# A graph layer on eight cores: item groups 7 to 12 prepared 2 to 12 tiles further ahead, and the three finishes of VectorE put behind its last low part

## The chip, the cores and the metric

The kernel runs on all 8 cores of one Trainium2 chip. Each core computes 1,250 of the 10,000 rows of the result. The time is device microseconds of the slowest core; a lower one is better. Profile and trace below are of one execution, and where no core is named they are those of core 4, which was the slowest.

## The reference, cut to what matters

```python
h_user = maximum(layernorm(x), 0)                # x: 10000 x 128
h = item_feat @ W_item.T + b_item                # 10000 x 128
b = h_user @ W_user.T + b_user
return x + relu(adj @ h + b)                     # adj: 10000 x 10000, fp32
```

Nearly all of the work is `adj @ h`: 400 MB of fp32 are read once, 50 MB by each core.

## The kernel before, in words

**The big product.** A core holds its slice of `adj` transposed: 10,000 items by 1,250 users. The items are cut into 78 tiles of 128 (and a tail of 16, handled apart). For each tile the 128 x 1,250 block is loaded, and three PSUM tensors `sums0`, `sums1`, `sums2` (512, 512 and 226 users wide, called banks) collect the product with the tile's 128 x 128 block of `h`. To keep fp32 accuracy each operand is split in a high part (rounded to the fp32r format) and a low part (the rest), and three products are summed: high by high, high by low, low by high.

**Pieces.** The unit of work is a piece (`PIECES`, L36 to L47). Pieces 0 to 71 are one tile each with all three banks. The last six tiles are cut by bank instead: pieces 72 to 74 are two tiles each of bank 0, 75 to 77 two tiles each of bank 1, and 78 to 80 three, two and one tile of bank 2. Pieces 0 to 5 and from 60 on are loaded one by one, the others two by two (`LOADS`).

**Each engine runs a list written out by hand.**
- SyncE (`load_pieces`, L311) issues the load of a piece into `a_ring`, a ring of 12 slots, when VectorE has finished the piece that held the slot. `raw_window` lowers the number of pieces that may be under way from 12 to 6 at the end. All DMAs, the item loads (`load_items`, L305) and the output (L334) go through this one queue.
- ScalarE (`high_piece`, L345) writes the high part to `high_ring`, 8 slots.
- VectorE (`low_piece`, L418) writes the low part to `low_ring`, 6 slots.
- TensorE (`multiply_high`, L510, and `multiply_low`, L525) does the three products of a piece in its order. Of the last three pieces it does the low products at the very end (L588).

**The item groups.** `h` itself is made on the way, six tiles at a time: 13 groups (0 to 12), of which group g holds tiles 6g to 6g+5. For each group SyncE loads 384 KB (L308), TensorE multiplies by `W_item` (`multiply_items`, L500), VectorE adds the bias (`add_bias`, L407, `h_sum`), ScalarE makes the high part (`high_h`, L342) and VectorE the low part (`low_h`, L414). From group 3 on the four places in the lists are given by leads in tiles: the load stands before the load of piece 6g-10 (`LOAD_BEFORE`), the product before piece 6g-9 (`H_BEFORE`), the bias after the low part of piece 6g-8 (`BIAS_AFTER`), the two splits after piece 6g-5 (`H_AFTER`). `h_high` and `h_low` have three slots, `h_sum` and the PSUM tensor `h_ps` two.

**The end.** `finish_bank` (L426) takes the maximum with 0 of a bank, adds `x` and writes `xo`; SyncE then stores these columns. The finish of bank 0 stands in VectorE's list after the low part of piece 75, those of banks 1 and 2 behind the last low part.

Of the kernel before, what the change touches and what calls it, by code (L numbers as in the profile page):

```python
# [24 lines left out]
USERS = N_USER // CORES  # L25
# [3 lines left out]
BANKS = len(WIDTHS)  # L29
# [1 line left out]
END_TILES = 6  # L31

END_CUTS = ((2, 2, 2), (2, 2, 2), (3, 2, 1))
UNIT = -(-USERS // 16) * 16

Piece = namedtuple("Piece", "tiles banks")  # L36
PIECES = []
for tile_ in range(TILES - END_TILES):
    PIECES.append(Piece((tile_,), tuple(range(BANKS))))
LAST_PIECE = []  # L40
# [20 lines left out]
GROUPS = len(GROUP_SIZES)  # L61
GROUP_TILE = [sum(GROUP_SIZES[:g]) for g in range(GROUPS)]
# [1 line left out]
GROUP_OF = [g for g, size in enumerate(GROUP_SIZES) for _ in range(size)]  # L64
GROUP_COLS = END_TILES * HID
LOAD_LEAD, H_LEAD, BIAS_LEAD, SPLIT_LEAD = 10, 9, 8, 5
ITEM_SLOTS, SUM_SLOTS, H_SLOTS = 4, 2, 3

def piece_before(g, tiles):

    return next(i for i, piece in enumerate(PIECES) if GROUP_TILE[g] - tiles in piece.tiles)

# [37 lines left out]
assert sum(GROUP_SIZES) == TILES and GROUP_TILE[-1] == TILES - END_TILES  # L114
assert all(piece_cols_ <= UNIT for piece_cols_ in (n * w for cuts, w in zip(END_CUTS, WIDTHS) for n in cuts))
assert len(END_CUTS[-1]) < min(HIGH_UNITS, LOW_UNITS + 1)
# [33 lines left out]
def raw_at(i):  # L150

    first = LOADS[LOAD_OF[i]][0]
    return first % A_UNITS * UNIT + sum(piece_cols(PIECES[k]) for k in range(first, i))

# [21 lines left out]
def build(nc, adj_blocks, adj_tail, x_rows, item_groups, first_cols, later_cols, out):  # L176
    ctx = ExitStack()
    with ctx:
# [6 lines left out]

        a_ring = sb("a_ring", [P, A_UNITS * UNIT])
        high_ring = sb("high_ring", [P, HIGH_UNITS * UNIT], F32R)
# [47 lines left out]
        piece_used = sem("piece_used")  # L235
# [36 lines left out]
        def group(tensor, slots, g):  # L272

            at = g % slots * GROUP_COLS
            return tensor[:, at:at + GROUP_SIZES[g] * HID]
# [61 lines left out]
        @block.scalar  # L337
        def _(act):
            def high_h(g):

                act.wait_ge(h_summed, g + 1)
                nc.scalar.activation(group(h_high, H_SLOTS, g), group(h_sum, SUM_SLOTS, g),  # L342
                                     ACT.Copy).then_inc(h_high_done, 1)

            def high_piece(i):  # L345
                act.wait_ge(a_in[LOAD_OF[i] % A_UNITS], (LOAD_OF[i] // A_UNITS + 1) * 16)
                if pieces_before(i, HIGH_UNITS):
                    act.wait_ge(piece_used, pieces_before(i, HIGH_UNITS))
                nc.scalar.activation(ring(high_ring, HIGH_UNITS, i), raw(i),  # L349
                                     ACT.Copy).then_inc(high_done, 1)  # L350


            act.wait_ge(eps_set, 1)
            nc.scalar.activation(std[:, 0:1], eps[:, :], ACT.Sqrt)
            high_h(0)
            for i in range(N_PIECES):
                high_piece(i)
                if i in X_COPY:
                    r = X_COPY.index(i)
                    act.wait_ge(x_t_done, r + 1)  # L360
                    nc.scalar.activation(xo[:, round_cols(r)], x_t_out(r), ACT.Copy).then_inc(x_t_copied, 1)
                if i == STATS_AFTER:
                    act.wait_ge(moments_done, 1)
                    nc.scalar.activation(std[:, :], mean_var[:, :, 1], ACT.Sqrt, bias=eps[:, 0:1]).then_inc(std_done, 1)
                for g in range(1, GROUPS):
                    if H_AFTER[g] == i:
                        high_h(g)
                if i in TAIL_HIGH:

                    act.wait_ge(tail_in, 16)  # L370
                    act.wait_ge(constants_set, 1)
                    p = STACK[2 * TAIL_HIGH.index(i)]
                    nc.scalar.activation(tail_moving[p:p + TAIL, :], tail_raw[:, :],  # L373
                                         ACT.Copy).then_inc(tail_high_done, 1)
                if i == TAIL_LOW[1]:

                    act.wait_ge(tail_low_done, 1)
                    nc.scalar.activation(tail_moving[STACK[3]:STACK[3] + TAIL, :],
                                         tail_moving[STACK[1]:STACK[1] + TAIL, :].bitcast(F32),
                                         ACT.Copy).then_inc(tail_stacked, 1)  # L380
                if i == TAIL_WEIGHTS:
                    act.wait_ge(tail_summed, 1)
                    nc.scalar.activation(tail_weights[:, :], tail_sum[:, :], ACT.Copy).then_inc(tail_weights_high, 1)
                if 0 <= i - RELU_FIRST < XG:

                    g = i - RELU_FIRST
                    if g == 0:
                        act.wait_ge(shift_done, 1)
                        act.wait_ge(x_t_done, ROUNDS)
                    rows = xr[:, g * HID:(g + 1) * HID]  # L390
                    nc.scalar.activation(rows, rows, ACT.Relu, bias=shift[:, g:g + 1],  # L391
                                         scale=rstd[:, g:g + 1]).then_inc(normal_done, 1)
                if i in USER_COPY:
                    r = USER_COPY.index(i)
                    cols = round_cols(r)
                    act.wait_ge(normal_t_done, r + 1)
                    nc.scalar.activation(user_t[:, cols], aux[:, 0:cols.stop - cols.start],
                                         ACT.Copy).then_inc(user_done, 1)

        @block.vector  # L400
        def _(dve):
# [9 lines left out]

            def low_h(g):
                dve.wait_ge(h_high_done, g + 1)
                nc.vector.tensor_tensor(group(h_low, H_SLOTS, g), group(h_sum, SUM_SLOTS, g),  # L414
                                        group(h_high, H_SLOTS, g).bitcast(F32),
                                        ALU.subtract).then_inc(h_low_done, 1)
# [9 lines left out]
            def finish_bank(b):  # L426

                dve.wait_ge(piece_used, LAST_PIECE[b] + 1)
                dve.wait_ge(x_t_copied, ROUNDS)
                cols = slice(BANK_AT[b], BANK_AT[b] + WIDTHS[b])  # L430
                nc.vector.scalar_tensor_tensor(out=xo[:, cols], in0=sums[b][:, 0:WIDTHS[b]], scalar=0.0,  # L431
                                               in1=xo[:, cols], op0=ALU.max,
                                               op1=ALU.add).then_inc(bank_finished, 1)
# [16 lines left out]
            for i in range(N_PIECES):  # L450
                low_piece(i)
                if i == STATS_AFTER:
                    dve.wait_ge(std_done, 1)
                    nc.vector.reciprocal(rstd[:, :], std[:, :]).then_inc(rstd_done, 1)

                    dve.wait_ge(rstd_done, 1)
                    nc.vector.scalar_tensor_tensor(out=shift[:, :], in0=mean_var[:, :, 0], scalar=-1.0, in1=rstd[:, :],
                                                   op0=ALU.mult, op1=ALU.mult).then_inc(shift_done, 1)
                for g in range(1, GROUPS):
                    if BIAS_AFTER[g] == i:  # L460
                        add_bias(g)
                for g in range(1, GROUPS):
                    if H_AFTER[g] == i:
                        low_h(g)
                if i == TAIL_SUM:
                    dve.wait_ge(later_in, 16)
                    dve.wait_ge(tail_multiplied, 1)
                    nc.vector.tensor_tensor(tail_sum[:, :], tail_out, b_tail, ALU.add).then_inc(tail_summed, 1)
                if i == TAIL_WEIGHTS:

                    dve.wait_ge(tail_weights_high, 1)
                    nc.vector.scalar_tensor_tensor(out=tail_weights[:, :], in0=tail_weights[:, :].bitcast(F32),
                                                   scalar=mask[:, 0:1], in1=tail_sum[:, :], op0=ALU.mult,
                                                   op1=ALU.add).then_inc(tail_weights_done, 1)
                if i == TAIL_LOW[0]:
                    dve.wait_ge(tail_high_done, 1)
                    nc.vector.tensor_tensor(tail_moving[STACK[1]:STACK[1] + TAIL, :], tail_raw[:, :],  # L477
                                            tail_moving[0:TAIL, :].bitcast(F32),
                                            ALU.subtract).then_inc(tail_low_done, 1)
                for b in range(BANKS - 2):  # L480
                    if LAST_PIECE[b] + 1 == i:
                        finish_bank(b)
            for b in range(BANKS - 2, BANKS):
                finish_bank(b)

        @block.tensor
# [159 lines left out]
```

## Time and profile before

| | |
|---|---|
| median of 3 runs | 183.60 us (183.26 to 184.22) |
| the profiled execution's own time | 183.43 us |
| its span on core 4, first to last instruction | 181.7 us |
| spans of the eight cores | 180.0 to 181.7 us |
| busy in the span | TensorE 168.0 us, VectorE 141.0 us, ScalarE 116.4 us |
| moved by DMA | 56.89 MB, mean 313 GB/s |

The span runs from the first to the last instruction of the core; the time of the execution holds 1.73 us more. Busy time of TensorE is that of its matmuls, which overlap a little, so what it waits for is read from the idle time ahead of an instruction. In the timeline rows `[0.41 <-ACT high_ring L349]` means that the engine sat idle for 0.41 us, and what ended it.

### The profile page before, as it was taken

The numbers are of one execution on the slowest core, as the hardware profiler recorded it, in microseconds if no ns is written. First come the engines' busy times: TensorE is split into PE (matmuls) and PEld (weight loads), VectorE is DVE, ScalarE is ACT, GpSimd is POOL, SyncE is SP. The second block draws the span as 40 slices with busy tenths as digits, with TensorE's granted clock in tenths as the row PEclk, the third lists the DMA queues.
The fourth block names the chain that finished last, engine by engine and source line by source line (L and its number), as shares of the span: only waits on it lengthen the run. The fifth ranks groups of instructions, "written<-read, shape, count | busy, mean of one in ns | idle before, by whom it ended". The sixth has DMA issues, their size and how long they took to land.

```text
span 181.7 us, 2434 instructions; the slowest of 8 cores (180.0 to 181.7 us)
## 1 busy us (share of the span) xinstructions
PE 168.0 (92%) x904; PEld 140.5 (77%) x904; DVE 141.0 (78%) x138; ACT 116.4 (64%) x117; POOL 0.7 (0%) x6
## 2 busy tenths in 40 slices
PE   6945999899899999999979999996999999999992
PEld 4824888688688888788868888884888888888882
DVE  2393698789588696695799896973987989987891
ACT  3174544887895784596677566735568858757840
POOL 1000000000000000000000000000000000000000
PEclk9999699999999999999999999999999999999999
DMA  6999999999999999999999999999999999999822
GB/s 191 248 280 334 333 341 328 325 357 341 332 341 321 356 321 327 365 333 326 327 337 341 323 363 328 331 334 353 325 323 333 335 332 331 325 323 326 261 88 83
DMA packets 10411, 56.89 MB, mean 313 GB/s; under 512 B 1168, under 2 KB 1680, under 8 KB 6944
## 3 DMA queue, kind: packets, MB, share of 16 engines
q1 hardware_dynamic: 10400, 56.74, 94.3%
q8 instruction: 7, 0.11, 0.2%
q14 instruction: 4, 0.03, 0.1%
HBM read 56.10 MB, written 0.64 MB: 312 GB/s over the span
## 4 chain that ended last, share of the span: by engine, by line
DMA 50%; PE 29%; DVE 7%; SPq 5%; issue 4%; ACT 3%; DVEq 0%
DMA a_ring<-adj_blocks 50%; PE sums L507 27%; DVE low_ring L422 5%; ACT high_ring L349 3%; SPq L318 3%; PE h_ps L500 2%; SPq L308 1%; DVE h_sum L407 1%; DVE tail_moving L477 1%; SPq L330 1%; DVE h_low L414 0%; SPq L328 0%; SPq L321 0%; DVE xo L431 0%; SPq L320 0%
## 5 line engine op out<-in xcount | busy, mean ns | idle before, releaser
L422 DVE TENSOR_TENSOR low_ring<-a_ring,high_ring 128x1250 fp32r<-128x1250 f32 (+3 forms) x81 | 111.6, 1408 | 27.8 <-ACT high_ring L349 27.3
L349 ACT ACTIVATE high_ring<-a_ring 128x1250 fp32r<-128x1250 f32 (+3 forms) x81 | 95.5, 1206 | 50.2 <-DMA a_ring<-adj_blocks 49.3
L507 PE MATMUL sums<-high_ring,h_high 128*128 128x512 f32 (+1 forms) x234 | 60.8, 366 | 6.7 <-ACT high_ring L349 6.7
L507 PE MATMUL sums<-low_ring,h_high 128*128 128x512 f32 (+1 forms) x234 | 59.2, 361 | 2.0 <-DVE low_ring L422 1.8
L507 PE MATMUL sums<-high_ring,h_low 128*128 128x512 f32 (+1 forms) x234 | 58.7, 357 | 0.0
L507 PEld LDWEIGHTS sums<-high_ring,h_high 128*128 128x128 f32 x234 | 38.5, 189 | 15.3 <-issue 9.6
L507 PEld LDWEIGHTS sums<-low_ring,h_high 128*128 128x128 f32 x234 | 38.5, 191 | 11.2 <-DVE low_ring L422 4.3
L507 PEld LDWEIGHTS sums<-high_ring,h_low 128*128 128x128 f32 x234 | 38.6, 191 | 7.1
L500 PE MATMUL h_ps<-first,item_ring 128*128 128x128 f32 x144 | 18.6, 280 | 0.0
L500 PEld LDWEIGHTS h_ps<-first,item_ring 128*128 128x128 f32 x144 | 17.6, 197 | 0.6
L407 DVE TENSOR_TENSOR h_sum<-h_ps,first 128x768 f32<-128x768 f32 x13 | 12.4, 953 | 6.3 <-PE h_ps L500 6.2
L342 ACT ACTIVATE h_high<-h_sum 128x768 fp32r<-128x768 f32 x13 | 10.8, 830 | 6.9 <-DVE h_sum L407 6.9
L414 DVE TENSOR_TENSOR h_low<-h_sum,h_high 128x768 fp32r<-128x768 f32 x13 | 12.4, 950 | 0.9 <-ACT h_high L342 0.9
L543 PE MATMUL sums<-tail_moving 128*128 128x512 f32 x15 | 5.7, 527 | 1.6 <-DVE tail_moving L437 1.6
L543 PEld LDWEIGHTS sums<-tail_moving 128*128 128x128 f32 x15 | 3.5, 254 | 2.2 <-DVE tail_moving L437 1.6
L391 ACT ACTIVATE xr<-xr,shift,rstd 128x128 f32<-128x128 f32 x10 | 4.8, 478 | 0.0
L431 DVE SCALAR_TENSOR_TENSOR xo<-sums,xo 128x512 f32<-128x512 f32 (+1 forms) x3 | 1.8, 590 | 1.7 <-PE sums L507 1.7
L582 PE MATMUL sums<-user_t,later 128*128 128x512 f32 (+1 forms) x6 | 2.6, 515 | 0.0
L373 ACT ACTIVATE tail_moving<-tail_raw 16x1250 fp32r<-16x1250 f32 x2 | 2.5, 1243 | 0.0
L444 DVE BATCH_NORM_STATS2 stats<-xr 128x6 f32<-128x128 f32 x10 | 2.0, 277 | 0.0
L537 PE MATMUL aux<-ident,xr 128*128 128x128 f32 x12 | 2.0, 272 | 0.0
L500 PEld LDWEIGHTS h_ps<-first 128*128 128x128 f32 x12 | 1.6, 208 | 0.4 <-DMA first<-first_cols 0.4
(32 smaller groups left out, 19.6 us busy)
## 6 DMA issues: line engine op xcount, KB each, us to landing
a_ring<-adj_blocks SPq DMA_DIRECT2D x27, 1250.0 KB, 21.1
a_ring<-adj_blocks SPq DMA_DIRECT2D x18, 625.0 KB, 10.0
item_ring<-item_groups SPq DMA_DIRECT2D x12, 384.0 KB, 21.7
a_ring<-adj_blocks SPq DMA_DIRECT2D x6, 512.0 KB, 7.3
xr<-x_rows SPq DMA_DIRECT2D x1, 640.0 KB, 6.2
first<-first_cols SPq DMA_DIRECT2D x1, 512.0 KB, 3.8
out<-xo SPq DMA_DIRECT2D x2, 256.0 KB, 2.4
a_ring<-adj_blocks SPq DMA_DIRECT2D x1, 339.0 KB, 5.0
```

The source lines that it names most:

```text
L318: sp.dma_start(a_ring[:, at:at + cols], source).then_inc(a_in[load % A_UNITS], 16)
L342: nc.scalar.activation(group(h_high, H_SLOTS, g), group(h_sum, SUM_SLOTS, g), ACT.Copy).then_inc(h_high_done, 1)
L349: nc.scalar.activation(ring(high_ring, HIGH_UNITS, i), raw(i), ACT.Copy).then_inc(high_done, 1)
L373: nc.scalar.activation(tail_moving[p:p + TAIL, :], tail_raw[:, :], ACT.Copy).then_inc(tail_high_done, 1)
L391: nc.scalar.activation(rows, rows, ACT.Relu, bias=shift[:, g:g + 1], scale=rstd[:, g:g + 1]).then_inc(normal_done, 1)
L407: nc.vector.tensor_tensor(group(h_sum, SUM_SLOTS, g).rearrange("p (t h) -> p t h", t=n), h_ps[g % 2][:, 0:n * HID].rearrange("p (t h) -> p ...
L414: nc.vector.tensor_tensor(group(h_low, H_SLOTS, g), group(h_sum, SUM_SLOTS, g), group(h_high, H_SLOTS, g).bitcast(F32), ALU.subtract).then ...
L422: nc.vector.tensor_tensor(ring(low_ring, LOW_UNITS, i), raw(i), ring(high_ring, HIGH_UNITS, i).bitcast(F32), ALU.subtract).then_inc(low_do ...
L500: last = nc.tensor.matmul(h_ps[g % 2][:, cols], items[:, cols], w_item, start=True, stop=True)
L507: return nc.tensor.matmul(sums[b][:, 0:WIDTHS[b]], weights[:, at:at + HID], moving[:, lo:hi], start=start, stop=stop)
L543: nc.tensor.matmul(to[:, 0:WIDTHS[0]], tail_moving[:, 0:P], tail_moving[:, 0:WIDTHS[0]], start=True, stop=True)
L582: nc.tensor.matmul(sums[b][:, 0:WIDTHS[b]], w_user, user_t[:, BANK_AT[b]:BANK_AT[b] + WIDTHS[b]], start=False, stop=False)
```

## The change

Four edits. `EARLIER[g]` is 0 for groups up to 6 and 2, 4, 6, 8, 10 and 12 tiles for groups 7 to 12. All four places of a group in the lists move ahead by it, so groups follow each other every four tiles instead of every six from group 7 on. `H_SLOTS` is 5 instead of 3, and the two splits now wait, from group 5 on, until the slot's old group has been used. The pitch of a slot in the three rings, `UNIT`, goes from 1,264 to 1,254 columns. And the finish of bank 0 moves behind the last low part, ahead of the other two.

```diff
-UNIT = -(-USERS // 16) * 16
+UNIT = USERS + 4
...
-ITEM_SLOTS, SUM_SLOTS, H_SLOTS = 4, 2, 3
+ITEM_SLOTS, SUM_SLOTS, H_SLOTS = 4, 2, 5
+EARLIER = [2 * max(g - 6, 0) for g in range(GROUPS)]
...
 def piece_before(g, tiles):
-    return next(i for i, piece in enumerate(PIECES) if GROUP_TILE[g] - tiles in piece.tiles)
+    return next(i for i, piece in enumerate(PIECES) if GROUP_TILE[g] - tiles - EARLIER[g] in piece.tiles)
...
             def high_h(g):
                 act.wait_ge(h_summed, g + 1)
+                if g >= H_SLOTS:
+                    act.wait_ge(piece_used, GROUP_TILE[g - H_SLOTS + 1])
...
             def low_h(g):
                 dve.wait_ge(h_high_done, g + 1)
+                if g >= H_SLOTS:
+                    dve.wait_ge(piece_used, GROUP_TILE[g - H_SLOTS + 1])
...
-                for b in range(BANKS - 2):
-                    if LAST_PIECE[b] + 1 == i:
-                        finish_bank(b)
-            for b in range(BANKS - 2, BANKS):
+            for b in range(BANKS):
                 finish_bank(b)
```

**SyncE, the loads from the middle on.** A row `128x2500` is the load of a pair of pieces, `128x768` that of an item group. Before, the last three groups:

```order
L308 DMA item_ring<-item_groups 128x768
L318 DMA a_ring<-adj_blocks 128x2500 x3
L308 DMA item_ring<-item_groups 128x768
L318 DMA a_ring<-adj_blocks 128x2500 x2
L318 DMA a_ring<-adj_blocks 128x1250 x2
L308 DMA item_ring<-item_groups 128x768
L318 DMA a_ring<-adj_blocks 128x1250 x10
```

And now:

```order
L309 DMA item_ring<-item_groups 128x768
L319 DMA a_ring<-adj_blocks 128x2500 x2
L309 DMA item_ring<-item_groups 128x768
L319 DMA a_ring<-adj_blocks 128x2500 x2
L309 DMA item_ring<-item_groups 128x768
L319 DMA a_ring<-adj_blocks 128x2500 x5
L319 DMA a_ring<-adj_blocks 128x1250 x12
```

Group 12 was loaded before piece 62 and is now loaded before piece 50; groups 10 and 11 went before pieces 50 and 56 and go before 42 and 46. Twenty-eight tiles follow the last item load now, sixteen did before.

**VectorE, the end of its list.** `h_sum` is the bias, `h_low` the low part of a group. Before, from the bias of group 12:

```order
L407 TENSOR_TENSOR h_sum<-h_ps0,first 128x768
L422 TENSOR_TENSOR low_ring<-a_ring,high_ring 128x1250 x3
L414 TENSOR_TENSOR h_low<-h_sum,h_high 128x768
L422 TENSOR_TENSOR low_ring<-a_ring,high_ring 128x1250 x4
L422 TENSOR_TENSOR low_ring<-a_ring,high_ring 128x1024 x4
L431 SCALAR_TENSOR_TENSOR xo<-sums0,xo 128x512
L422 TENSOR_TENSOR low_ring<-a_ring,high_ring 128x1024 x2
L422 TENSOR_TENSOR low_ring<-a_ring,high_ring 128x678
L422 TENSOR_TENSOR low_ring<-a_ring,high_ring 128x452
L422 TENSOR_TENSOR low_ring<-a_ring,high_ring 128x226
L431 SCALAR_TENSOR_TENSOR xo<-sums1,xo 128x512
L431 SCALAR_TENSOR_TENSOR xo<-sums2,xo 128x226
```

And now:

```order
L410 TENSOR_TENSOR h_sum<-h_ps0,first 128x768
L427 TENSOR_TENSOR low_ring<-a_ring,high_ring 128x1250 x3
L419 TENSOR_TENSOR h_low<-h_sum,h_high 128x768
L427 TENSOR_TENSOR low_ring<-a_ring,high_ring 128x1250 x16
L427 TENSOR_TENSOR low_ring<-a_ring,high_ring 128x1024 x6
L427 TENSOR_TENSOR low_ring<-a_ring,high_ring 128x678
L427 TENSOR_TENSOR low_ring<-a_ring,high_ring 128x452
L427 TENSOR_TENSOR low_ring<-a_ring,high_ring 128x226
L436 SCALAR_TENSOR_TENSOR xo<-sums0,xo 128x512
L436 SCALAR_TENSOR_TENSOR xo<-sums1,xo 128x512
L436 SCALAR_TENSOR_TENSOR xo<-sums2,xo 128x226
```

Sixteen whole tiles follow the last work on a group instead of four, and no finish stands between low parts.

## Rows read from the trace of the kernel before

**Rows 1.** The page: busy time, granted clock in 40 slices, DMA.
```profile
PE 168.0 (92%) x904; PEld 140.5 (77%) x904; DVE 141.0 (78%) x138; ACT 116.4 (64%) x117; POOL 0.7 (0%) x6
...
PEclk9999699999999999999999999999999999999999
...
DMA packets 10411, 56.89 MB, mean 313 GB/s; under 512 B 1168, under 2 KB 1680, under 8 KB 6944
```
**Rows 2.** Windows, core 5: window, length, busy of engines, PEclk, DMA share, GB/s.
```profile
100.00:120.00 20.00, 20.00 (x117) 17.34 (x116) 16.75 (x14) 13.20 (x13) 0.00 (x0) 1.00 1.00 335
...
170.00:175.00 5.00, 5.00 (x24) 4.02 (x23) 3.96 (x5) 3.53 (x6) 0.00 (x0) 1.00 0.67 224
```
**Rows 3.** End of the chain that ended last, core 5: start, length, what.
```profile
140.90 10.37 PE sums L507 x54
151.27 1.34 PE h_ps L500 x12
152.62 25.91 PE sums L507 x135
```
**Rows 4.** Timeline of TensorE, core 5: its waits for pieces 50 and 56.
```profile
124.68 0.81 PE L507 MATMUL sums<-high_ring,h_high 128*128 128x512 f32 x3 [0.56 <-ACT high_ring L349]
137.31 0.81 PE L507 MATMUL sums<-high_ring,h_high 128*128 128x512 f32 x3 [0.41 <-ACT high_ring L349]
```
**Rows 5.** Timeline of ScalarE, core 5: pieces 56 and 57, 76, and 77 to 80.
```profile
135.92 2.39 ACT L349 ACTIVATE high_ring<-a_ring 128x1250 fp32r<-128x1250 f32 x2 [1.97 <-DMA a_ring<-adj_blocks]
171.56 1.06 ACT L349 ACTIVATE high_ring<-a_ring 128x1024 fp32r<-128x1024 f32 x1 [1.24 <-DMA a_ring<-adj_blocks]
172.85 2.47 ACT L349 ACTIVATE high_ring<-a_ring 128x1024 fp32r<-128x1024 f32 x4 [0.23 <-DMA a_ring<-adj_blocks]
```
**Rows 6.** Timeline of TensorE, core 4: waits for the low part of piece 35, for piece 50.
```profile
95.29 0.83 PE L507 MATMUL sums<-low_ring,h_high 128*128 128x512 f32 x3 [0.97 <-DVE low_ring L422]
125.53 0.81 PE L507 MATMUL sums<-high_ring,h_high 128*128 128x512 f32 x3 [1.78 <-ACT high_ring L349]
```
**Rows 7.** Timeline of TensorE at the end, core 5: pieces 76, 78, and the last products.
```profile
173.58 0.63 PE L507 MATMUL sums<-high_ring,h_high 128*128 128x512 f32 x2
176.35 0.49 PE L507 MATMUL sums<-high_ring,h_high 128*128 128x226 f32 x3
177.68 0.83 PE L507 MATMUL sums<-low_ring,h_high 128*128 128x226 f32 x6
```
**Rows 8.** Timeline of VectorE at the end, core 5.
```profile
172.38 0.69 DVE L431 SCALAR_TENSOR_TENSOR xo<-sums,xo 128x512 f32<-128x512 f32 x1 [0.80 <-PE sums L507]
172.98 3.96 DVE L422 TENSOR_TENSOR low_ring<-a_ring,high_ring 128x1024 fp32r<-128x1024 f32 x5
176.87 0.68 DVE L431 SCALAR_TENSOR_TENSOR xo<-sums,xo 128x512 f32<-128x512 f32 x1
178.55 0.39 DVE L431 SCALAR_TENSOR_TENSOR xo<-sums,xo 128x226 f32<-128x226 f32 x1 [1.00 <-PE sums L507]
```
**Rows 9.** The page, DMA issues: KB each, median us from issue to landing.
```profile
out<-xo SPq DMA_DIRECT2D x2, 256.0 KB, 2.4
```
**Rows 10.** Window of the last stores, core 4 (columns of rows 2).
```profile
178.00:179.00 1.00, 0.50 (x5) 0.31 (x3) 0.39 (x1) 0.00 (x0) 0.00 (x0) 1.00 0.58 223
```
**Rows 11.** The page, groups of instructions: busy, mean ns | idle before, releaser.
```profile
L422 DVE TENSOR_TENSOR low_ring<-a_ring,high_ring 128x1250 fp32r<-128x1250 f32 (+3 forms) x81 | 111.6, 1408 | 27.8 <-ACT high_ring L349 27.3
...
L414 DVE TENSOR_TENSOR h_low<-h_sum,h_high 128x768 fp32r<-128x768 f32 x13 | 12.4, 950 | 0.9 <-ACT h_high L342 0.9
```
**Rows 12.** The chain, core 4: TensorE's product of group 10.
```profile
127.78 1.34 PE h_ps L500 x12
```
**Rows 13.** Timeline of VectorE, core 4: the bias of group 10.
```profile
129.65 0.95 DVE L407 TENSOR_TENSOR h_sum<-h_ps,first 128x768 f32<-128x768 f32 x1
```
**Rows 14.** Span and mean granted clock of core 5.
```profile
core 5: 181.6 us, clock 0.998
```

## Prediction

> **What bounds the kernel now.** I began with the page. TensorE is busy for 168.0 of 181.7 us at a granted clock of 0.9 or more in all slices but one, so it is the first suspect [rows 1]. The windows show a second: from 100 to 120 us the DMA engines are busy at a share of 1.00 and bring 335 GB/s, while TensorE is busy throughout [rows 2]. Both are full at once, so the reader has to see which one waits for the other, and where.
>
> A tile is 640,000 bytes, at 335 GB/s 1.91 us, and an item group of 393,216 bytes is 1.17 us. TensorE takes 10.37 us for six tiles, 1.73 us each, and 1.34 us for a group's product [rows 3]. Per six tiles that is 12.6 us of DMA against 11.7 us of TensorE: the loads are the slower side by some 7%, and TensorE must fall idle now and then. It does so where an item load has held back a pair. On core 5 it waits 0.56 us for piece 50 and 0.41 us for piece 56, both for ScalarE [rows 4], which waited 1.97 us for the DMA of piece 56 [rows 5]. After that it never waits again: from 137.31 us a chain of TensorE alone runs to the last finish at 178.55 us [rows 3, 8]. On core 4 the last wait is the one for piece 50, 1.78 us long [rows 6].
>
> The end is close on all sides. On core 5 ScalarE has piece 76 ready at 171.56 + 1.06 = 172.62 us [rows 5], and TensorE starts it at 173.58 us [rows 7]: it lags by 0.96 us. VectorE does its last five low parts from 172.98 us on, right after the finish of bank 0, and its finish of bank 1 at once behind them, so it too has only the 1.00 us of idle time ahead of the last finish to spare [rows 8].
>
> **The change, part by part.**
>
> *Products off the end.* The sums are made for core 5, then core 4. After piece 50 TensorE has three group products before (10, 11, 12) and one now: 2 x 1.34 = 2.68 us less. But the two item loads that went between pieces 50 and 62 now stand ahead of piece 50. The queue was already full there, so piece 50 arrives 2 x 1.17 = 2.34 us later. The path from the arrival of piece 50 to the end gets 2.34 - 2.68 = -0.34 us, and on core 5 the wait of 0.41 us for piece 56 goes as well: -0.75 us. From piece 56 on, one item load more is ahead and two products are gone: +1.17 - 2.68 = -1.51 us. From piece 62 on the bytes ahead are the same as before, so these pieces arrive when they did. The latest of these paths counts: **-0.75 us on core 5, -0.34 us on core 4**, as far as TensorE goes.
>
> *The arrivals at the end.* Pieces 76 to 80 arrive when they did, since their bytes and their issue (by the low parts of pieces 70 to 74) are the same. TensorE can then start piece 76 at most 0.96 us earlier, less what VectorE needs for the low part.
>
> *The finishes.* VectorE may start the low part of piece 76 at 172.62 us instead of 172.98 us, and ends the five at 172.62 + 3.96 = 176.58 us. Finishes 0 and 1 follow, some 0.65 us each as they stand in the rows with their overlap (0.69 and 0.68 us alone): 177.9 us, where the finish of bank 2 can start. TensorE's end by the same reckoning: high part 77 at 172.85 + 1.06 = 173.91 us [rows 5], its low part at about 175.05 us (1.14 us for 1,024 of the 3,404 columns that take 3.96 us, 1.19 us, less a start in overlap), then 0.45 us for its product, 2.2 us for bank 2 (176.35 to 178.51 us before [rows 7]), 177.7 us. So **VectorE ends last, at 177.9 us against 178.55 us: -0.65 us**. The move of finish 0 thus gives back 0.35 us ahead of the low parts, and spends 0.65 us of VectorE's slack behind them.
>
> *The stores.* The store of bank 0 was done long before the end. It now goes out 0.65 us ahead of that of bank 1, and this one 0.65 us ahead of the last. A store of 256 KB takes 2.4 us to land [rows 9], and the engines moved 223 GB/s at a share of 0.58 [rows 10], about 384 GB/s if full: 0.7 us of engine time each. They can hold back the last one by 0 to 0.7 us; I take +0.1 us, since the issues are nearly as far apart as the service time.
>
> *The new waits.* Group 12's splits stand after piece 55 and wait for 48 used pieces. ScalarE's own high part of piece 55 already waits for 48, and VectorE's low part for 50. They cost nothing, and groups 7 to 11 wait for less. Bounds: 0, and one wait of a piece, 1.73 us, hidden in any case unless it falls behind piece 50.
>
> *The middle.* Groups 7 to 12 now take 4 x 1.91 + 1.17 = 8.8 us of DMA and 4 x 1.73 + 1.34 = 8.3 us of TensorE per four tiles: the loads stay the slower side, and cover it. VectorE needs 4 x 1.41 + 2 x 0.95 = 7.5 us [rows 11]. Its bias waits for the product: group 10's product ended at 129.12 us [rows 12], its bias began at 129.65 us [rows 13], so half a microsecond of play. If the play is gone, TensorE loses it out of a stretch where it waits for the loads anyway. The 0.97 us at piece 35 [rows 6], where a bias and the tail's low part meet on VectorE, should go, and give nothing for the same reason.
>
> *The pitch.* Slots started at multiples of 5,056 bytes, all multiples of 64; now at multiples of 5,016, which are not. For reads of ScalarE and VectorE this is shown at no cost: the second piece of each pair already starts 5,000 bytes on, and the pair takes 2.39 us, 0.96 ns a column, against 1.06 us or 1.04 ns a column for piece 76, which starts on a slot [rows 5]. For DMA writes no row has an unaligned start. Below: nothing. Above: one more line of 64 bytes for each packet of 56.89 MB / 10,411 = 5,464 bytes, 1.2% of the 150 us at a share of 1.00, +1.8 us. I take 0, as 335 GB/s here against the 384 GB/s reckoned from the stores looks like a limit on the reading side. The Trainium skill (DMA: Bandwidth & Descriptors, "How a descriptor splits into AXI transactions") speaks against the edit: a descriptor that starts off a 256-byte boundary costs an extra transaction whose unused bytes still take beats of 32 bytes. By that rule a partial beat per packet would be 0.6%, an estimate of +0.9 us; no row here shows it yet.
>
> *Sum.* The slowest core is set by the smaller gains: -0.34 us (late piece 50) to -0.75 us by TensorE, -0.65 us by VectorE, +0.1 us of stores: **-0.4 us**. The profiled execution's own 183.43 us becomes 183.0 us; the median of the runs is 0.17 us above that execution, so the forecast is **183.2 us**.
>
> **Rivals.**
>
> *The arrivals at the end move too* (faster, 25%). DMA share falls to 0.67 from 170 to 175 us [rows 2]; the last loads are gated by VectorE's low parts, and two operations of 0.95 us each leave VectorE between pieces 64 and 67. If loads issued earlier use that idle share, the path from piece 56 (-1.51 us) is nearer: -1.2 us, 182.4 us. Against it: the low parts of pieces 70 to 74 wait for arrivals, not for VectorE.
>
> *Nothing is left* (10%). A late pair such as core 4's piece 50 gives -0.34 us, and stores in a row take 0.3 us: 183.6 us.
>
> *The writes get slower* (slower, 10%). Unaligned slots cost each load between half of the upper bound above and all of it. The loads bound the kernel, so it all shows: +0.9 to +1.8 us, less the 0.4: 183.7 to 185.0 us, I take 184.5 us. It decides as soon as the mean rate from 100 to 120 us falls under some 333 GB/s.
>
> *The middle chokes* (5%). Bias, product and item load come in each fourth tile, VectorE waits for TensorE, low parts come late and the ring of 12 drains: TensorE's lag grows past what the last 28 tiles win back (0.18 us each, 5 us). Price: one such wait of 0.97 us, less the 0.4: 184.2 us.
>
> **How the numbers follow.** Differences within 0.5% (0.9 us) are about what a measurement of this kernel can tell from none. The forecast has 50%, its own range 182.8 to 183.6 us. Faster by over 0.5% (under 182.7 us) is the first rival and little more: 26%. Slower by over 0.5% (over 184.5 us) is half of the third, the far side of the fourth and what I have not seen: 13%. The rest, 61%, lies between. The range reaches to the first rival's time and to that of the third: 182.2 to 184.4 us.
>
> **What the profile after would show.** Right: no wait of TensorE after piece 50 but short ones at the end; its chain from piece 50 on holds one group product; arrivals of pieces 62 and later at the same times within jitter; VectorE's last eight operations back to back, with the idle time before the last finish at zero, and that finish near 178 us. Wrong: the last high part starts over 0.5 us earlier or later than before (ScalarE at 172.85 us); GB/s in the middle lower by 1%; a wait of `h_sum` for TensorE of over 1 us; the last store landing later behind its finish than before, where core 5's span ends 2.7 us behind 178.94 us [rows 14]; TensorE still in the chain at the end with the finish waiting 1.0 us.

## The result, and the profile after

The changed kernel takes 184.62 us (median of 22 runs) against 183.82 us for the kernel before, measured again beside it (22 runs): a ratio of 1.004, 95% interval 1.0022 to 1.0058. It is 0.7 us slower, where 0.4 us faster was forecast, and 0.2 us above the range. The sign was wrong.

The span of the slowest core went from 181.7 to 182.9 us. First the chain that ended last on core 5, the core on which the sums were made (start, length, what):

```profile
102.56 23.48 DMA a_ring<-adj_blocks
126.04 0.02 issue
126.06 1.26 ACT high_ring L352
127.32 0.14 issue
127.46 1.38 PE sums L509 x6
128.84 0.03 issue
128.86 0.84 PE sums L509 x3
129.70 1.34 PE h_ps L502 x12
131.04 46.81 PE sums L509 x243
177.85 0.02 issue
177.88 0.39 DVE xo L436
```

This is the picture that was forecast. TensorE starts piece 50 at 127.46 us instead of 124.68 us [rows 4], 2.78 us later (reckoned: 2.34). From there TensorE does one group product instead of three (groups 10, 11 and 12 before; that of group 12 in [rows 3]), and the products of 27 tiles in one stretch of 46.81 us. The last finish starts at 177.88 us instead of 178.55 us [rows 8]; 177.9 us was reckoned. VectorE at the end, same core:

```profile
172.36 4.12 DVE L427 TENSOR_TENSOR low_ring<-a_ring,high_ring 128x1024 fp32r<-128x1024 f32 x5 [0.66 <-ACT high_ring L352]
176.39 1.28 DVE L436 SCALAR_TENSOR_TENSOR xo<-sums,xo 128x512 f32<-128x512 f32 x2
177.88 0.39 DVE L436 SCALAR_TENSOR_TENSOR xo<-sums,xo 128x226 f32<-128x226 f32 x1 [0.20 <-PE sums L509]
```

The five low parts start at 172.36 instead of 172.98 us, two finishes follow at once, and only 0.20 us of idle time is left ahead of the third. But the core's span is 182.3 us, 0.7 us longer. What lies behind the last finish is SyncE's stores. Windows of core 5 (columns as in rows 2):

```profile
178.00:179.00 1.00, 0.00 (x0) 0.00 (x0) 0.27 (x1) 0.00 (x0) 0.00 (x0) 1.00 1.00 369
179.00:180.00 1.00, 0.00 (x0) 0.00 (x0) 0.00 (x0) 0.00 (x0) 0.00 (x0) 1.00 0.98 244
180.00:181.00 1.00, 0.00 (x0) 0.00 (x0) 0.00 (x0) 0.00 (x0) 0.00 (x0) 1.00 0.02 5
```

From 178.27 us on no engine computes, and for two microseconds the DMA engines are full with 640,000 bytes of stores. The DMA view of the same core from 174 to 184 us shows it in slices of 0.25 us, with the median time from issue to landing in the last column:

```profile
DMA  0000000000000002999999950000000000000000
GB/s 0 0 0 0 0 0 0 0 0 0 0 0 0 0 0 90 369 369 393 344 418 231 224 105 18 0 0 0 0 0 0 0 0 0 0 33 0 0 0 0
...
out<-xo SPq DMA_DIRECT2D x2, 256.0 KB, 3.2
out<-xo SPq DMA_DIRECT2D x1, 113.0 KB, 3.3
```

And the same view of the kernel before, where the store of bank 0 was long done, bank 1's takes slices 17 to 20 and bank 2's 23 to 25 with nothing ahead of it (the first slice is 0):

```profile
DMA  9940000000000000039940076000000010000000
GB/s 372 385 180 0 0 0 0 0 0 0 0 0 0 0 0 0 0 123 377 393 156 0 0 246 214 4 0 0 0 0 0 0 33 0 0 0 0 0 0 0
...
out<-xo SPq DMA_DIRECT2D x1, 256.0 KB, 2.3
out<-xo SPq DMA_DIRECT2D x1, 113.0 KB, 1.9
```

The last store of 113 KB takes 3.3 us to land instead of 1.9 us. In both kernels its data has passed by 180.5 us, although the finish ended 0.67 us earlier; and the span then ends 0.7 us later still, so the landing behind the last byte got longer too. The balance, as means over the eight cores of the two profiles:

| | before | after | moved |
|---|---|---|---|
| ScalarE's last high part ends | 174.95 us | 174.81 us | -0.14 |
| the last finish ends | 178.61 us | 178.13 us | -0.48 |
| from there to the end of the span | 2.66 us | 3.99 us | +1.33 |

-0.48 + 1.33 = +0.85 us in this pair of profiles, against 0.7 us measured in the runs. TensorE's waits after 100 us (those the timeline names) fell from 1.14 to 0.54 us per core.

### The profile page after: what moved, and what is told of

It reads as the page before. It is cut to its first block, busy times and chain, and to the rows that moved or that the text cites. A ratio compares the mean times of both kernels' runs of the same rounds, so it can differ in the third digit from the quotient of the medians.

```text
span 182.9 us, 2450 instructions; the slowest of 8 cores (181.3 to 182.9 us)
## 1 busy us (share of the span) xinstructions
PE 170.6 (93%) x904; PEld 142.1 (78%) x904; DVE 141.7 (78%) x138; ACT 116.1 (64%) x117; POOL 0.7 (0%) x6
## 4 chain that ended last, share of the span: by engine, by line
DMA 58%; PE 28%; ACT 4%; DVE 3%; issue 3%; SPq 2%; DVEq 0%; ACTq 0%
DMA a_ring<-adj_blocks 58%; PE sums L509 27%; ACT high_ring L352 3%; DVE low_ring L427 3%; SPq L319 1%; PE h_ps L502 1%; SPq L329 0%; SPq L309 0%; ACT xr L394 0%; SPq L322 0%; DVE xo L436 0%; SPq L321 0%; DVEq L418 0%; DVEq L426 0%; ACTq L351 0%
## 5 line engine op out<-in xcount | busy, mean ns | idle before, releaser
L509 PE MATMUL sums<-low_ring,h_high 128*128 128x512 f32 (+1 forms) x234 | 59.9, 364 | 2.6 <-DVE low_ring L427 2.4
L509 PEld LDWEIGHTS sums<-high_ring,h_high 128*128 128x128 f32 x234 | 39.1, 192 | 12.0 <-issue 6.0
L502 PE MATMUL h_ps<-first,item_ring 128*128 128x128 f32 x144 | 18.1, 275 | 0.0
L502 PEld LDWEIGHTS h_ps<-first,item_ring 128*128 128x128 f32 x144 | 17.0, 192 | 0.5
L502 PEld LDWEIGHTS h_ps<-first 128*128 128x128 f32 x12 | 2.6, 330 | 0.4 <-DMA first<-first_cols 0.4
L502 PE MATMUL h_ps<-first 128*128 128x128 f32 x12 | 2.9, 428 | 0.0
```

Of the source, the lines that this page charges most:

```text
L502: last = nc.tensor.matmul(h_ps[g % 2][:, cols], items[:, cols], w_item, start=True, stop=True)
L509: return nc.tensor.matmul(sums[b][:, 0:WIDTHS[b]], weights[:, at:at + HID], moving[:, lo:hi], start=start, stop=stop)
```

## The experiments

Each kernel was timed beside the kernel before on the same chip, and ratios are to that. On the chip of e1 to e11 the kernel before took 186.4 us, on e12's 183.1 us, so 0.1% is 0.19 us. "Behind the finish" below is the mean over eight cores from the end of the last finish to the end of the span, and "finish behind ScalarE" that from ScalarE's last high part to the end of the last finish; both come from one profile a kernel, so they carry the scatter of one execution, while the ratios are of the medians. No profile of the kernel before was taken on the chip of e1 to e11; e3, which differs from it only by the pitch of the slots, stands in for it: behind the finish 2.59 us, finish behind ScalarE 3.60 us.

**e1: the finish of bank 0 put back, the leads kept.**

```diff
-            for b in range(BANKS):
+                for b in range(BANKS - 2):
+                    if LAST_PIECE[b] + 1 == i:
+                        finish_bank(b)
+            for b in range(BANKS - 2, BANKS):
                 finish_bank(b)
```

> The changed kernel with the finish of bank 0 put back behind the low part of piece 75; leads, slots and pitch stay changed. Theory 1, the stores: three stores within 1.5 us hold back the last one by 1.4 to 1.8 us and that is the whole loss. Then this kernel is 0.3 to 0.8 us faster than before (the finish on bank 2 some 0.5 us earlier, the last store landing 1.9 to 2.0 us behind its issue). Theory 2, the leads or the pitch cost time in the middle: it stays 0.4 us or more slower than before.

Measured: 1.0000 (0.9978 to 1.0023), behind the finish 2.90 us. The loss is gone, so it lies in the move of the finish. But there is no gain either, where 0.3 to 0.8 us were expected: the leads by themselves brought nothing that shows, and at most the 0.4 us at the edge of the interval.

**e2: only the move of the finish, on the kernel before.**

```diff
-                for b in range(BANKS - 2):
-                    if LAST_PIECE[b] + 1 == i:
-                        finish_bank(b)
-            for b in range(BANKS - 2, BANKS):
+            for b in range(BANKS):
                 finish_bank(b)
```

> The kernel before with only the move of the finish of bank 0 behind the last low part. Theory 1: the last store lands 3.3 to 3.8 us behind its issue instead of 1.9 to 2.0, so 0.9 to 1.6 us slower than before. Theory 2 (the loss is in the middle): within 0.3 us of before.

Measured: 1.0036 (1.0008 to 1.0063), +0.7 us, under the expected 0.9 to 1.6 us but the whole of the loss. Behind the finish it is 3.20 us in the mean, and it scatters between the cores from 2.63 us to 4.44 us, the latter on the slowest (186.0 us). What goes with the scatter is when the neighbouring core stores. Cores 5 and 7 issue their three stores at the same times of their own spans (from 180.29 and 180.27 us). But core 4 began its own 1.53 us ahead of core 5, and core 6 only 0.68 us ahead of core 7. The DMA view from 178 to 188 us, core 5:

```profile
GB/s 0 0 0 0 0 0 0 0 0 0 0 0 172 369 369 393 385 367 354 152 0 0 0 0 0 0 33 0 0 0 0 0 0 0 0 0 0 0 0 0
...
out<-xo SPq DMA_DIRECT2D x1, 113.0 KB, 2.0
```

And core 7:

```profile
GB/s 0 0 0 0 0 0 0 0 0 0 0 0 213 385 377 377 369 358 218 192 69 4 0 0 0 0 0 0 0 0 0 0 0 0 33 0 0 0 0 0
...
out<-xo SPq DMA_DIRECT2D x1, 113.0 KB, 3.7
```

The same block of stores keeps its rate to the end and its last store lands 2.0 us behind its issue on core 5; on core 7 the rate falls to 218 GB/s and the last store lands after 3.7 us.

**e3: only the pitch.**

```diff
-UNIT = -(-USERS // 16) * 16
+UNIT = USERS + 4
```

> The kernel before with only the pitch of the ring slots at 1,254 columns. Theory 1: within 0.2 us of before, the rate from 100 to 120 us unchanged at 334 to 340 GB/s. The rival of the writes that get slower: 0.9 to 1.8 us slower, the rate 1% lower.

Measured: 1.0004 (0.9979 to 1.0029). Its rate from 100 to 120 us is 330 to 334 GB/s on the eight cores, under the 334 to 340 that were expected and in the region that would have spoken for slower writes. But that is the chip: on it kernels with the old pitch have the same rates, e8 330 to 334, e4 327 to 334, e2 325 to 335. On the chip of the first profiles the changed kernel has 334 to 340, the kernel before 335 to 341. Unaligned slots cost nothing above 0.5 us.

**e4: VectorE's list as before, only the store of bank 0 held until bank 1 is finished.**

```diff
-                sp.wait_ge(bank_finished, b + 1)
+                sp.wait_ge(bank_finished, max(b + 1, 2))
```

> The kernel before with the store of bank 0 held on SyncE until bank 1 is finished; VectorE's list is that of before. Theory 1: two stores of 256 KB back to back, the last store some 1.4 us behind them; it queues behind 0.7 us of them at most, so 0.3 to 1.2 us slower than before. If it is VectorE's finishes in a row and not the stores that cost the time: within 0.2 us of before.

Measured: 1.0039 (1.0016 to 1.0063), +0.7 us, with behind the finish at 4.07 us. No instruction of VectorE moved in its list, and the loss is that of e2 and of the change. So it is the stores and not the place of the finish on VectorE. The DMA view of its core 5 from 174 to 184 us:

```profile
DMA  8998884210000000000000000299999995000000
GB/s 264 298 315 307 304 293 166 87 36 14 0 0 0 0 0 0 0 0 0 0 0 0 0 0 0 90 369 385 377 385 352 277 206 112 7 0 0 0 0 0
```

From slice 25 on the three stores run in one block, nine slices long, as in the changed kernel.

**e5: the changed kernel without the store of bank 0** (the first 512 columns of the output are not written).

```diff
-            for b in range(BANKS):
+            for b in range(1, BANKS):
                 sp.wait_ge(bank_finished, b + 1)
```

> The changed kernel without the store of bank 0 (the first 512 columns of the output are not written). Theory 1, the stores in a row: two stores of 369 KB in all instead of 625 KB, 0.7 us of engine time less ahead of the last one, so 0.5 to 0.9 us less than the changed kernel, that is within 0.3 us of before. If the bytes of the stores don't matter but the places of the finishes do: as the changed kernel, 0.6 us or more over before.

Measured: 1.0002 (0.9976 to 1.0029), behind the finish 2.92 us. With 256 KB less in the block the finishes can stand in a row at no cost above 0.5 us.

**e6 and e7: the finish of bank 0 two pieces later, behind low part 77, with the leads and without.**

```diff
-                    if LAST_PIECE[b] + 1 == i:
+                    if LAST_PIECE[b] + 3 == i:
```

> The changed kernel with the finish of bank 0 behind the low part of piece 77: TensorE has finished bank 0 by then, so VectorE does not wait, and its store is under way 2 us or more before that of bank 1. Theory 1 (stores cost, leads give little because of the arrivals): 0 to 0.5 us faster than before. If the leads give what the prediction reckoned: 0.5 us faster or more.

> The kernel before with only the finish of bank 0 moved two pieces later, behind the low part of piece 77. Theory 1: within 0.3 us of before, as the stores stay apart and VectorE was not last. If any later store of bank 0 costs: 0.3 us or more slower.

Measured: e6 1.0022 (0.9997 to 1.0047), e7 1.0013 (0.9988 to 1.0037), behind the finish 3.53 and 3.10 us. Both intervals hold 1, so no loss is shown; no gain either, which was the hope for e6. In e7 VectorE is held up by 0.7 us before the finish of bank 1, and that store too comes closer to the last: on core 0 the finishes of banks 1 and 2 are one block from 178.71 us. With the leads (e6) and without (e7) the times don't differ by more than their intervals, a second sign that the leads are worth little here.

**e8: the kernel before with much less for TensorE**: the high by low products of pieces 56 to 71 are left out.

```diff
                 pe.wait_ge(h_low_done, g + 1)
+                if 56 <= i < 72:
+                    return
                 for tile in piece.tiles:
```

> The kernel before with the high by low products of pieces 56 to 71 left out: 16 times 0.58 us = 9.2 us less of TensorE after piece 56, loads unchanged (the output loses accuracy in these tiles). If the arrivals at the end cap what any relief of TensorE can bring: only 0.3 to 1.0 us faster than before, TensorE waiting for the DMA up to the last pieces. If TensorE alone sets the end: 2 us or more faster. The prediction's cap for core 5 was 0.65 to 0.96 us.

Measured: 1.0007 (0.9984 to 1.003). 9.2 us of TensorE's work taken out, over three times what the leads move off the end, and nothing gained; the 0.3 us that was expected at the least is just the end of the interval. Waits took up more than half of it: TensorE waits 6.7 us per core after 100 us, against 1.5 us in e3.

Another part went to the clock. On five of the cores the granted clock fell to 0.50, 1.2 GHz in place of 2.4, for some 3 us. On core 5 TensorE had been busy for 1.38 of 2 us before it fell (columns as in rows 2):

```profile
160.00:162.00 2.00, 1.38 (x6) 0.97 (x6) 1.78 (x3) 1.25 (x1) 0.00 (x0) 1.00 1.00 307
162.00:164.00 2.00, 1.31 (x5) 0.91 (x4) 1.07 (x2) 1.25 (x1) 0.00 (x0) 0.75 0.98 327
164.00:166.00 2.00, 2.00 (x7) 1.36 (x6) 1.52 (x2) 1.25 (x1) 0.00 (x0) 0.50 1.01 314
```

That does not explain the missing gain: cores 0, 2 and 3 have a granted clock of 0.97 or more in every stretch of 2 us from 100 us to their last finish, and their spans of 183.9, 183.2 and 182.3 us are no shorter than those of the others (182.2 to 184.1 us). The end of the chain on core 5 shows where it hangs now (start, length, what):

```profile
156.70 9.34 DMA a_ring<-adj_blocks
166.06 1.26 ACT high_ring L349
167.32 0.02 issue
167.35 1.47 DVE low_ring L422
168.82 0.14 issue
168.96 11.25 PE sums L507 x57
180.23 0.39 DVE xo L431
```

A load that arrives at 166 us leads to the last 11.25 us of TensorE. It is that of piece 71. Its low part and pieces 72 to 80 need those 11 us of TensorE whatever was saved before them, and they can't start before they arrive. So what sets the finish is the arrival of the last ten pieces and the work on them.

**e9: the loads of item groups 11 and 12 left out** (their products read what groups 7 and 8 left in the slots).

```diff
-                    if LOAD_BEFORE[g] in pieces:
+                    if LOAD_BEFORE[g] in pieces and g < 11:
                         load_items(g)
...
-                    pe.wait_ge(item_in[g % ITEM_SLOTS], item_loads(g) * 16)
+                    pe.wait_ge(item_in[g % ITEM_SLOTS], (item_loads(g) - (g > 10)) * 16)
```

> The kernel before without the loads of item groups 11 and 12 (their products read what groups 7 and 8 left in the slots, so the output is another one); TensorE, ScalarE and VectorE do the same work. 2 x 393,216 bytes less of DMA, 2.34 us at 335 GB/s. If the loads set the end and TensorE follows them: 1.5 to 2.4 us faster than before, though TensorE's last wait was at 137 us. If TensorE's own work from its last wait on sets it: at most the 0.4 to 1.8 us of waits that were left.

Measured: 0.9926 (0.9901 to 0.9952), -1.4 us, just short of the 1.5 us that was expected if the loads set the end. It lies within the 0.4 to 1.8 us of the other expectation too, so this run by itself does not choose between them; e8 does, where TensorE's work was cut and nothing came of it. No compute work was saved here, yet the time falls. ScalarE's last high part ends some 2 us earlier than in e1 to e8 (175.0 against 177.0 to 177.5 us; the kernel before took 186.4 us on all these chips), but the finish behind ScalarE grows from e3's 3.60 to 3.92 us: TensorE's own work begins to bind.

**e12: both, without those loads and without those products.** The two edits of e9 and e8 together.

> The kernel before without the loads of item groups 11 and 12 and also without the high by low products of pieces 56 to 71 (the output loses both). Without the loads alone it was 1.4 us faster and the last finish then came 3.9 us behind ScalarE's last operation instead of 3.6; TensorE's relief alone gave nothing. If the two limits lie this close, both together give what the loads are worth, 2.1 to 2.6 us faster than before. If something else had taken over in the run without the loads: no more than 1.6 us.

Measured: 0.9855 (0.9812 to 0.9897), -2.7 us (183.1 to 180.2 us; the interval is -2.0 to -3.4 us, the expectation 2.1 to 2.6 us). The rival, no more than 1.6 us, is out. With the loads lighter, the same relief of TensorE that was worth nothing in e8 is worth 1.3 us more than e9 (0.4 to 2.2 us by the two intervals). So TensorE's own limit lies not far below that of the loads; e9 puts it some 1.4 us below.

**e10: the changed kernel with the last store on ScalarE's queue.**

```diff
-            for b in range(BANKS):
+            for b in range(BANKS - 1):
                 sp.wait_ge(bank_finished, b + 1)
...
+            act.wait_ge(bank_finished, BANKS)
+            nc.scalar.dma_start(out[:, BANK_AT[2]:USERS], xo[:, BANK_AT[2]:USERS]).then_inc(out_stored, 16)
```

> The changed kernel with the store of bank 2 issued by ScalarE, on its own queue, instead of behind the two others on SyncE's. If the order in the queue holds the last store back: 0.3 to 0.8 us less than the changed kernel, within 0.3 us of before. If it is the bytes of three stores on the 16 DMA engines: no gain, 0.4 to 0.9 us over before like the changed kernel.

Measured: 1.0042 (1.0018 to 1.0065), as the changed kernel. Another queue does not help, so the order in SyncE's queue is not what holds the last store back. The Trainium skill (Trainium Kernel Development and Optimization, Key Constraints) says that DMAs issued from several engines run on the same 16 DMA engines, and that only issue time is saved. This run agrees: with a queue of its own for the last store the ratio is 1.0042. Its profile by itself would mislead: it is of the fastest of the twelve executions (185.85 us), and has only 3.13 us behind the finish.

**e11: the store of bank 1 held until bank 2 is finished**, bank 0's as early as before.

```diff
-                sp.wait_ge(bank_finished, b + 1)
+                sp.wait_ge(bank_finished, (1, 3, 3)[b])
```

> The kernel before with the store of bank 1 held until bank 2 is finished, so that stores 1 and 2 go out together, while bank 0's goes early as before. Theory 1: the last store waits for 256 KB, 0.7 us, and the issue of two in a row adds 0.35 us: 0.7 to 1.1 us over before.

Measured: 1.0030 (1.0011 to 1.0050), +0.6 us, a little under the expected 0.7 to 1.1 us, behind the finish 3.75 us. This is not only the bytes: the last store is issued behind that of bank 1 and so some 0.5 us later after its finish (the two issues on SyncE take 0.82 us together, the last one 0.33 us). In e5, where the store of bank 1 went out at its own finish, the same two stores cost nothing that shows.

## Why the prediction was wrong

**The step that failed is "The stores".** It reckoned 0.7 us of engine time for each store of 256 KB, saw issues 0.65 us apart, and took +0.1 us out of bounds of 0 to 0.7 us. Measured is +1.33 us behind the finish in the profiles; even the upper bound was only half of that. On core 5 the last bytes leave about as late as before, though the last finish ends 0.67 us earlier: that part is engine time, near the upper bound of the step. The 640,000 bytes move at 369 GB/s in the first microsecond and at 244 GB/s in the second, not at the 384 GB/s reckoned. What comes behind the last byte got some 0.7 us longer too (the data ends by 180.5 us in both, the span at 181.6 and 182.3 us), and that was in no term at all: the step counted engine time and not the landing. e4 and e5 show that the stores are the loss, as far as their intervals of some 0.5 us tell: moving one store alone makes it (1.0039), leaving one out takes it away (1.0002).

**When the block is dear.** The traces show one thing more. Four kernels have all three stores in a block: the changed one, e2, e4 and e10. Take the cores in neighbouring pairs (0 and 1, 2 and 3, 4 and 5, 6 and 7), each core's time from its own first instruction:

| first stores of the two neighbours are issued | cores | behind the finish | mean |
|---|---|---|---|
| 1.2 us or more apart | 10 | 2.43 to 3.19 us | 2.80 us |
| less than 1 us apart | 22 | 3.07 to 4.97 us | 3.96 us |

The kernel before has 2.66 us. So where the neighbour stores at another time, the block costs about the +0.1 us that was reckoned; where both store at once, it costs over a microsecond. In the changed kernel's profile all four pairs are 0.27 to 0.61 us apart. The step reckoned one core by itself. This is a reading of the traces and no experiment: no run shifted one core of a pair on purpose, how far apart the first instructions of two cores lie is not on record, and what the two share is not shown.

**Products off the end, and the finishes: close on this pair of profiles, and in part by luck.** Piece 50 came 2.78 us later against 2.34 us reckoned, and one product is left in the chain. The last finish began at 177.88 us against 177.9 us, but not by the path that was reckoned. ScalarE had piece 76 ready at 172.32 us, 0.3 us earlier than before, where no change was forecast. VectorE, reckoned last at 177.9 us, was done at 177.67 us. TensorE, reckoned at 177.7 us, ended last. The errors cancel. ScalarE of the kernel after, core 5, piece 76:

```profile
171.26 1.06 ACT L352 ACTIVATE high_ring<-a_ring 128x1024 fp32r<-128x1024 f32 x1 [0.82 <-DMA a_ring<-adj_blocks]
```

**The arrivals at the end: the right mechanism, given too little weight.** The prediction capped TensorE's gain at 0.96 us by the lag at piece 76, less VectorE's need. e1, with the finish where it was and the leads kept, found 1.0000, and its finish behind ScalarE is 3.44 us against 3.60 us in e3, a gain of 0.16 us only. e8 shows why: with 9.2 us less of TensorE's work the time stays, as the last pieces arrive when they do. The unbroken chain of TensorE from 137 us on [rows 3] read like a bound. It was one only in the sense that TensorE ran at the pace of the loads and a little behind them. Whether the -0.48 us of the two profiles above was real or scatter between profiles, e1's interval of 0.4 us to either side leaves open.

**The pitch, the new waits, the middle: nothing, as forecast.** e3 bounds the pitch (1.0004). The estimate that the prediction worked out from the Trainium skill (DMA: Bandwidth & Descriptors, "How a descriptor splits into AXI transactions") was +0.9 us; e3's interval ends at +0.5 us, so no such cost shows in loads of this kind. The collision at piece 35 is all but gone: TensorE's wait for a low part there fell from 0.97 to 0.24 us on core 4 and from 0.40 to 0.21 us on core 5, and no gain of it shows.

**The sums.** Two do not come out. The slowest core was to be set by the smaller gains, and core 4's own terms, -0.34 and +0.1 us, give -0.24 us and not -0.4 us. And the rival of the slower writes begins at 184.1 us (183.6 + 0.9 - 0.4), not at 183.7 us. Neither would have brought the forecast to 184.62 us.

**The rivals and the signs.** No rival named what happened. "Nothing is left" had stores in a row at 0.3 us and came nearest. The rival on the slow side was the pitch, which was the wrong one: among the terms, the stores had the bound most worth doubting, as nothing at all hides the last store, while 9.2 us of TensorE ahead of the last arrivals weighed nothing (e8). But among the signs of being wrong the prediction did name the right one, the last store landing later behind its finish than before. Core 5's span ends 4.03 us behind the last finish instead of 2.66 us.

## What to carry to other kernels

What stands behind the last instruction has no cover. An edit that frees an engine at the end by bunching the output stores pays for it in full, so spread the stores, and price a bunch by the time from issue to landing and not by bytes over rate. A price taken from one core by itself can be too low: look at what its neighbour does at that moment. And an unbroken chain of one engine is no proof that it is the bound: where a second resource is also full, take work off the first and look (e8), before a schedule is bent to relieve it.

## What the runs showed of the hardware

- A store of 113 KB that lands 1.9 us behind its issue when alone takes 3.3 us (core 5) behind two of 256 KB, and a second issuing queue does not win back the loss (e10: 1.0042).
- Three stores of 640,000 bytes in all moved at 369 GB/s in their first and 244 GB/s in their second microsecond on core 5 of the changed kernel, where the neighbour stored 0.27 us ahead. On core 5 of e2, whose neighbour was 1.53 us ahead, each full slice of 0.25 us ran at 354 to 393 GB/s, and the last store landed after 2.0 us.
- Ring slots at multiples of 5,016 bytes, not aligned to 64, load as fast as those at multiples of 5,056 within the interval (e3: 1.0004, 0.9979 to 1.0029).
- With gaps in TensorE's work (busy 1.38 of 2 us on core 5 of e8) the granted clock fell from 1.00 to 0.50, which is 1.2 GHz in place of 2.4.
